# The run of values behind the third pair of maxima in a quad of the attention cores

**Trace summary.** How to read it: one execution, slowest core, us unless ns; L and a number is a source line. 1 busy time by engine, 2 the same in 40 slices (tenths; PEclk the granted TensorE clock), 3 DMA queues, 4 the chain that set the end, 5 groups by cost and what they waited for, 6 DMA issues and landing times.

```text
span 4139.5 us, 114659 instructions
## 1 busy us (share of the span) xinstructions
PE 3933.4 (95%) x37000; PEld 2930.8 (71%) x37000; DVE 2940.1 (71%) x8927; ACT 2421.3 (58%) x4545; POOL 2102.2 (51%) x2759
## 2 busy tenths in 40 slices
PE   5999999999999999999999999999999999999986
PEld 4677777777777777777777777777777777777764
DVE  4677777777777777777777777777777777777762
ACT  1465666566566566566566556556556566666653
POOL 3454554554555555555555555555555555555532
PEclk8999999999999999999999999999999999999997
DMA  3435445445545545545544544544554554554431
GB/s 100 85 78 91 85 74 91 87 71 91 88 71 90 84 78 88 81 82 86 82 83 84 83 84 82 84 86 80 84 88 80 82 89 80 80 89 83 78 51 28
DMA packets 384895, 337.44 MB, mean 82 GB/s; under 512 B 51792, under 2 KB 376528, under 8 KB 376528
## 3 DMA queue, kind: packets, MB, share of 16 engines
q1 hardware_dynamic: 384848, 336.83, 48.3%
HBM read 81.23 MB, written 19.37 MB: 24 GB/s over the span
## 4 chain that ended last, share of the span: by engine, by line
PE 70%; DVE 16%; ACT 6%; issue 4%; POOL 3%; DVEq 0%; DMA 0%; SPq 0%; POOLq 0%; ACTq 0%
PE sc_bank L1039 12%; PE mx_bank L897 12%; PE av_bank L956 10%; PE sc_bank L941 8%; DVE maxes L654 7%; PE work L1000 6%; PE sc_bank L1011 4%; PE work L967 3%; PE sc_bank L987 3%; ACT xn L554 3%; PE work L1011 3%; PE work L1149 3%; PE sc_bank L1022 2%; PE sc_bank L1000 2%; POOL rstd L405 2%
## 5 line engine op out<-in xcount | busy, mean ns | idle before, releaser
L654 DVE TENSOR_REDUCE maxes<-mx_bank 128x2 f32<-128x394 f32 (+1 forms) x3072 | 1648.0, 561 | 598.5 <-PE mx_bank L897 582.5
L514 ACT ACTIVATE probs<-sc_bank 128x788 f32<-128x788 f32 (+1 forms) x1536 | 1202.4, 822 | 387.7 <-PE sc_bank L941 366.5
L897 PE MATMUL mx_bank<-stack_k,stack_q 96*128 96x197 bf16 (+1 forms) x6144 | 1023.3, 253 | 49.4 <-DVE maxes L654 20.9
L897 PEld LDWEIGHTS mx_bank<-stack_k,stack_q 96*128 96x128 bf16 (+1 forms) x6144 | 525.8, 107 | 431.2 <-DVE maxes L654 245.2
L941 PE MATMUL sc_bank<-stack_q,stack_k 99*128 99x197 bf16 (+1 forms) x6144 | 809.0, 249 | 6.8 <-DMA stack_q<-mparts 3.7
L388 POOL TENSOR_TENSOR parts<-rest,ones 128x394 bf16<-128x394 f32 x384 | 324.0, 844 | 926.2 <-DVE rest L697 926.2
L956 PE MATMUL av_bank<-probs,val 128*32 128x197 f32 x12288 | 672.1, 336 | 1.4 <-ACT probs L514 1.4
L941 PEld LDWEIGHTS sc_bank<-stack_q,stack_k 99*128 99x128 bf16 (+1 forms) x6144 | 565.2, 105 | 44.5 <-issue 16.3
L1039 PE MATMUL sc_bank<-const,xin 128*128 128x192 f32 (+1 forms) x3072 | 543.3, 327 | 0.8 <-DVE down_b L644 0.7
L1039 PEld LDWEIGHTS sc_bank<-const,xin 128*128 128x128 f32 (+1 forms) x3072 | 455.1, 166 | 28.3 <-issue 1.3
L956 PEld LDWEIGHTS av_bank<-probs,val 128*32 128x32 f32 x12288 | 320.9, 109 | 178.1 <-issue 61.4
(11 more groups left out here) (141 smaller groups left out, 6216.5 us busy)
## 6 DMA issues: line engine op xcount, KB each, us to landing
xin<-x_dram SPq DMA_DIRECT2D x64, 1182.0 KB, 5.1
stack_q<-parts SPq DMA_DIRECT2D x768, 98.5 KB, 3.7
stack_k<-parts SPq DMA_DIRECT2D x768, 98.5 KB, 4.9
stack_q<-parts SPq DMA_DIRECT2D x768, 49.2 KB, 4.3
stack_k<-parts SPq DMA_DIRECT2D x768, 49.2 KB, 2.3
out_dram<-res SPq DMA_DIRECT2D x64, 192.0 KB
out_dram<-res SPq DMA_DIRECT2D x64, 103.5 KB
const<-const_dram SPq DMA_DIRECT2D x1, 3683.0 KB, 11.8
```

The source lines that it names most:

```text
L514: nc.scalar.activation(probs[0:R, q % 2, T, :, :].rearrange("p (k h) s -> p k h s", k=2), sc_bank[T][0:R, :, 0:2 * S].rearrange("p k (h s) ...
L654: nc.vector.tensor_reduce(maxes[0:ROWS[T], 2 * b + T, h:h + 2], mx_bank[step % 2][0:ROWS[T], 0:2 * S].rearrange("p (h s) -> p h s", h=2), ...
L897: last = nc.tensor.matmul(mx_bank[step % 2][0:ROWS[T], h * S:(h + 1) * S], part(stack_q[s], KS, h0 + h, b, COLS[T]), part(stack_k[s], KS, ...
```

**Old kernel.**

| what | value |
| --- | --- |
| time, median of 3 runs | 4141.23 us (4140.54 to 4141.41) |
| the profiled execution | 4141.26 us, span 4139.5 us |
| PE busy | 3933.4 us, 95% |
| PEld busy | 2930.8 us, 71% |
| DVE busy | 2940.1 us, 71% |
| ACT busy | 2421.3 us, 58% |
| POOL busy | 2102.2 us, 51% |
| granted clock of TensorE, mean | 0.985 |
| reduction of the maxima, L654 | 3072 of 561 ns |

**Computes.**

```python
tokens = einsum('npi,di->npd', patches, W_map) + b_map     # and a class token, positions
x = layernorm over a whole image (tokens)
att = softmax(einsum('bshd,bthd->bhst', q, k) / sqrt(16))   # first attention, per head
h = tokens + einsum('bhst,bthd->bshd', att, v)
h = h + attention(layernorm(h)) @ w_proj + b_proj          # second attention
h = h + ffn(layernorm(h))                                  # 192 -> 128 -> 192 -> 192, layernorm
```

**Modification.** In the list that gives the order of a quad's steps, the run of values stands last, behind the third step for maxima; it stood between the second and the third. Nothing else differs: VectorE and ScalarE have the same instructions in the same order, and the matmuls inside each of TensorE's steps are the same too.

```diff
-ORDER = ["scores", "scores", "maxima", "scores", "scores", "maxima", "values", "maxima"]
+ORDER = ["scores", "scores", "maxima", "scores", "scores", "maxima", "maxima", "values"]
```

**Forecast.** TensorE, busy 95% of the span, was taken to set the time. New bank waits of 2.9 us a unit, less 0.4 and 0.7 us given back, left 1.8 us, times 64 units 115 us: 4,258 us, range 4,210 to 4,320.

**Effect.** The kernel now needs 1.9% more time.

| | before | after |
| --- | --- | --- |
| median of 6 runs | 4140.89 us (4139.78 to 4141.45) | 4218.05 us (4216.77 to 4221.83) |
| ratio to before | | 1.019, 95% interval 1.0178 to 1.0201 |
| profiled execution | | 4216.77 us, span 4214.9 us |
| TensorE busy | 3933.4 us, 95% | 3947.1 us, 94% |
| VectorE busy | 2940.1 us, 71% | 2885.6 us, 68% |

What follows compares the result with a forecast made beforehand.

Steps and rivals of the forecast that it cites:

- The wait of 0.32 us, taken from the first quads: In each quad the third pair for maxima waits for its bank; 0.32 us, as in a core's first quad without values.
- Nine such waits, 2.9 us a unit, less 0.7 us of older waits for VectorE: Ten quads of two images have values, one wait is covered; of 3.8 us idle before maxima loads, 0.7 us goes.
- 0.4 us given back at the ends of the cores: The max columns' wait for VectorE, 0.20 us in a core, goes as the last reduction comes before the values.
- 64 units: The net loss of 1.8 us for a unit of two images was taken 64 times, 115 us.
- The way to the other side, old waits gone wholly, about 4,115 us: VectorE's 3.8 us of waits before maxima loads vanish almost wholly and outweigh the new ones; faster by over 0.2%: chance 0.04.

**Why the prediction was right in direction and range, and its size too large by half.**

The forecast was 4,258 us in a range of 4,210 to 4,320, about 117 us slower; 4218.05 us was measured, 77.2 us slower and near the lower end of the range.

**The main cause** is a wait of TensorE for a PSUM bank. The matmuls for the row maxima use two banks in turn. (A pair is the two matmuls of one step; a quad is a group of eight matmuls for scores, six for maxima and one run of values.) From the start of a pair it takes 0.37 us until VectorE's reduction begins and 0.56 us for the reduction, and with the hand-over TensorE writes the bank again after about 1.00 us. In the old order the run of values (0.80 us) lay between the second and third pair of a quad and covered this; in the new one only 0.69 us of matmuls lie between the starts of first and third. TensorE stands still for the other 0.31 us, and a quad goes from 2.12 to 2.43 us. Two changes to the kernels show it. With VectorE reducing 32 columns a head (0.22 us) in both orders, the new one was no longer 77.2 us slower but 15 us faster (3996.3 against 4011.5 us). With the values still at the end, but two pairs of scores between any two pairs for maxima, the kernel took 4090.8 us, less than the 4140.5 us before.

The Trainium skill, PSUM — Partial Sum Buffer, "PSUM bank collisions raise a hardware error", tells to guard PSUM by bank with semaphores, because the chip doesn't stall two engines that meet in one. The kernel does this, and so the wait stands in the trace, as 0.34 us of idle time until VectorE's maxima at 2068.01 us; what a collision does, no run here shows.

Point by point:

- **The wait of 0.32 us, taken from the first quads, which had this order already: right.** Five quads grew by 0.30, 0.32, 0.31, 0.31 and 0.32 us.
- **Nine such waits, 2.9 us a unit, less 0.7 us of older waits for VectorE: near in sum, partly by luck.** The growth of all quads was 2.35 us a turn, where 2.2 had been put. VectorE did not catch up everywhere: two quads of the second core, at 2.63 and 2.46 us, already waited for VectorE, and came out at 2.66 and 2.44, as a pair waits for the later of two causes and not for their sum. The last quad of the first core grew by 0.27 us. Another quad of the second core grew by 0.51 us, where VectorE had other work between its reductions; that was in no term and offsets part of what the two others saved. The 0.7 us was taken from 245 us of idle time ahead of the loads for maxima, read as waits for VectorE; 130 us of it are the 0.31 us behind each run of values, which is there whatever released the load.
- **0.4 us given back at the ends of the cores: the step that failed.** It was 1.03 us a turn. The max columns gained 0.26 us in each core (0.20 was put), and a term was missing: with no pair for maxima between them, the last two runs of values save a further 0.26 us a core beside that pair's own 0.17 us. With the old order kept in each core's last quad alone both gifts are gone, and the kernel took 4235.4 us, 17 us more than with the full change.
- **64 units: 59.** The loop has 59 full turns, and 59 x 1.31 us = 77.3 us; the units outside it add little (2.4 us ahead of the loop, 4.7 us less behind it). Net 1.8 us for 64 units gave 115 us.
- **The way to the other side, old waits gone wholly, about 4,115 us: it didn't occur, and its price doesn't follow from its terms.** 2.9 - 0.4 - 3.8 is -1.3 us a unit, about 4,058 us. Nor could it have occurred in full, as just 115 of the 245 us stood anywhere but behind a run of values. These 115 us rose to 271.

The entry that the profile newly shows, 126.6 us of score loads idle until the exponentials, is not the loss. It was 156.4 us with the new order and the short reduction, a kernel that was faster than its control in the old order. All but 5 of the 126.6 us are the 0.31 us behind a run of values.

Why the joined runs save time is in part open. The change of number format is not the reason: a bf16 pair between two f32 matmuls of the patches costs 0.17 us, as it does among bf16 scores. In the timeline of PE before:

```profile
2037.79 0.34 PE L897 MATMUL mx_bank<-stack_k,stack_q 96*69 96x197 bf16 x2
2037.96 1.14 PE L1039 MATMUL sc_bank<-const,xin 128*69 128x192 f32 x6
```

What is left is the run of values itself, whose weights are 32 columns wide (128*32). Where anything else follows a run, the first load behind it comes 0.31 us late, before f32 matmuls too; where a second run follows, it doesn't. No run here changes the width of the weights alone, so this isn't shown as the cause.

**What to carry to other kernels.**

For two buffers in turn, take the time from a producer's start to its buffer being free (here 1.00 us) and compare it with what stands between every producer and the one after next. One long piece of foreign work is worth most where this distance is short, and moving it costs just the part that it no longer covers. Then look at the ends of a loop, where the same move can make like pieces adjoin, and count the turns that truly have the pattern. Before a total of idle time is booked as waits that can go, look whether the same idle time also stands where nothing was waited for; here 130 of 245 us did.

**What the runs showed of the hardware that was not expected.**

- A pair of bf16 matmuls put between two runs of values (f32, weights of 32 columns) cost 0.43 us of TensorE's time: 1.90 us against 1.47 us for the same two runs. The same pair costs 0.17 us among bf16 scores and among f32 matmuls with wide weights.
- The first weight load behind a run of values was idle for 0.31 us in 764 of 765 places of the kernel before, ahead of bf16 and f32 matmuls alike, and the profile puts this idle time down to whichever semaphore came last.
- Reductions from PSUM: 394 f32 elements 0.561 us, 64 elements 0.221 us, so 330 elements more take 0.340 us, 1.03 ns each. The Trainium skill, VectorE: DVE Perf Modes, "The perf-mode tier table", has the reduction at one element a cycle whatever the memory, and the trace agrees. By the formula in its section on the TRN2 errata, 120 + N cycles at 0.96 GHz, an estimate is 0.535 and 0.192 us; both measured ones are 0.03 us longer, and the measured ones decide.
